# ScalarE copies the second transposed tile of x before the first reordered tile of x1

## What was changed

In the steps that have a step s+2, ScalarE's copy of the second transposed tile of x is moved ahead of the first reorder copy of x1. No other engine's program changes.

```diff
                 else:
                     gm_out(s + 1)
                     if has(s, 2):
-                        x_transposed(s + 2, (0,))
+                        x_transposed(s + 2, (0, 1))
                     x1_reorder(s + 1, 0)
-                    if has(s, 2):
-                        x_transposed(s + 2, (1,))
                     x1_reorder(s + 1, 1)
                     if has(s, 2):
                         x_transposed(s + 2, (2, 3))
```

## What the kernel has to compute

```python
# x: (128, 32, 512) float32
x = x + L0_ffn(L0_cond(x, cond, ...))   # per-sample mix of channels, then top-2-of-4 low-rank experts
x = x + L1_ffn(L1_cond(x, cond, ...))   # grouped 9-tap convolution over h, then 512x512 weight
                                        #   plus top-2-of-8 low-rank experts behind a small router
return x
```

## Baseline

| | before |
|---|---|
| median of 3 runs | 313.7 us |
| profiled execution | 313.72 us, span 312.0 us |
| TensorE matmul busy | 294.0 us (94%) |
| VectorE busy | 198.7 us (64%) |
| ScalarE busy | 124.6 us (40%) |
| GpSimd busy | 97.5 us (31%) |
| gather of x1 (xg<-x1d), issue to landing | 4.5 us and 3.5 us |
| chain that ended last | TensorE 71%, VectorE 11%, DMA 7%, ScalarE 4% |

### One profiled run, no edit

The page is one execution under the profiler, slowest core; times in us unless marked ns, Lnnn a source line. Parts: engine busy times, 40 slices in busy tenths (PEclk is TensorE's granted clock), DMA queues, the critical chain, the costliest instruction groups (busy, mean ns, idle before and its releaser), DMA issues.

```text
span 312.0 us, 6202 instructions
## 1 busy us (share of the span) xinstructions
PE 294.0 (94%) x2015; PEld 241.7 (77%) x2015; DVE 198.7 (64%) x503; ACT 124.6 (40%) x261; POOL 97.5 (31%) x127
## 2 busy tenths in 40 slices
PE   7899989989999999999999999999999999898993
PEld 6899867768887788778877887788777877576882
DVE  1469774643749474946494749474958555878784
ACT  4424545424822482248223822382238226111420
POOL 5255215114311421142114211422112316216660
PEclk9999999999999999999999999999999999999998
DMA  6868499796679375947694678466546880004886
GB/s 132 250 131 249 143 239 216 212 184 119 162 225 188 101 196 175 203 101 177 217 179 100 173 226 171 100 171 188 111 100 178 199 165 0 0 2 181 324 326 249
DMA packets 74024, 52.76 MB, mean 169 GB/s; under 512 B 44156, under 2 KB 61004, under 8 KB 74000
## 3 DMA queue, kind: packets, MB, share of 16 engines
q1 hardware_dynamic: 72752, 51.75, 64.9%
q10 hardware_dynamic: 848, 0.55, 0.7%
q0 software_dynamic: 400, 0.16, 0.3%
HBM read 35.67 MB, written 16.78 MB: 168 GB/s over the span
## 4 chain that ended last, share of the span: by engine, by line
PE 71%; DVE 11%; DMA 7%; ACT 4%; issue 4%; SPq 1%; POOL 0%; DVEq 0%; ACTq 0%; POOLq 0%
PE ps_g L1095 13%; PE ps_d L1095 12%; PE ps_a L1056 8%; PE ps_c L1230 7%; PE ps_a L1045 4%; PE ps_t L1246 4%; DMA xg<-x1d 4%; DMA x1d<-xq 3%; PE ps_d L1271 2%; PE ps_v L1068 2%; PE ps_d L1272 2%; ACT xT L555 2%; PE ps_d L1116 1%; PE ps_d L1438 1%; PE ps_d L1442 1%
## 5 line engine op out<-in xcount | busy, mean ns | idle before, releaser
L491 POOL TENSOR_TENSOR o1l<-o,o1h 128x512 fp32r<-128x512 f32 x30 | 39.3, 1311 | 153.3 <-ACT o L616 153.3
L1095 PE MATMUL ps_d<-wt_hi,o1h 128*128 128x336 f32 (+1 forms) x120 | 41.1, 342 | 0.3 <-DVE y_all L931 0.3
L1095 PE MATMUL ps_d<-wt_hi,o1l 128*128 128x336 f32 (+1 forms) x120 | 38.7, 323 | 0.0
L1095 PE MATMUL ps_d<-wt_lo,o1h 128*128 128x336 f32 (+1 forms) x120 | 38.6, 322 | 0.0
L604 ACT ACTIVATE xq<-y_all 128x512 f32 (+1 forms) x29 | 32.6, 1148 | 12.5 <-DVE y_all L931 7.9
L925 DVE TENSOR_TENSOR oT<-ps_c,biasT 128x512 f32<-128x512 f32 x32 | 21.9, 685 | 23.2 <-PE ps_c L1230 23.2
L1095 PE MATMUL ps_g<-wt_hi,o1h 128*128 128x336 f32 x112 | 35.7, 319 | 0.6 <-ACT tmp_all L631 0.4
L1095 PE MATMUL ps_g<-wt_hi,o1l 128*128 128x336 f32 x112 | 35.5, 317 | 0.0
L1230 PE MATMUL ps_c<-xg,cw 96*32 96x512 f32 x256 | 34.1, 605 | 1.4 <-DMA xg<-x1d 1.4
L1095 PE MATMUL ps_g<-wt_lo,o1h 128*128 128x336 f32 x112 | 35.4, 316 | 0.0
L1056 PEld LDWEIGHTS ps_a<-pm,xT 128*128 128x128 f32 x256 | 29.7, 192 | 0.6 <-ACT xT L555 0.5
(11 more groups left out here) (244 smaller groups left out, 590.8 us busy)
## 6 DMA issues: line engine op xcount, KB each, us to landing
xg<-x1d SPq DMA_DIRECT2D x64, 254.0 KB, 4.5
xg<-x1d SPq DMA_DIRECT2D x32, 256.0 KB, 3.5
x1d<-xq SPq DMA_DIRECT2D x30, 256.0 KB, 3.2
xs<-in_x_dram SPq DMA_DIRECT2D x6, 1024.0 KB, 6.0
out_dram<-xT SPq DMA_DIRECT2D x16, 256.0 KB, 2.2
out_dram<-xg SPq DMA_DIRECT2D x16, 256.0 KB, 2.1
y_all<-in_x_dram SPq DMA_DIRECT2D x1, 1024.0 KB, 8.3
y_all<-in_L_ffn_weight_dram SPq DMA_DIRECT2D x1, 1024.0 KB, 6.5
```

The source lines that it names most:

```text
L491: pool.tensor_tensor(lo, o1[t % 2][:, :, :], hi.bitcast(fp32), ALU.subtract).then_inc(s_o1l, 1)
L1095: last = T.matmul(bank[:, 0:columns], a[:, Q - 1 - q, :], w[:, q, first:first + columns], start=(q == 0 and n == 0), stop=(q == Q - 1 and ...
```

## Measured

The kernel now needs 1.1% less time.

The changed kernel takes 309.73 us (median of 14 runs, 308.9 to 313.25) against 313.66 us (median of 14, 312.57 to 317.89). The ratio is 0.9894, with a 95% interval of 0.9862 to 0.9926.

The account below looks back on a forecast made before the run. TensorE, busy 94% of the span, was taken as the bound; five waits of 0.65 to 0.7 us removed sum to 3.2 to 3.5 us, nothing taken back, giving 310.4 us, 8 times in 10 between 309.3 and 312.3.

Parts of the forecast that it names:

- TensorE's wait for one PSUM bank: Fourth tile's transposes of a later x need ScalarE's copy of the second; TensorE's idle 0.65 us there goes.
- ScalarE merely fills idle time: ScalarE's moved copy runs while it waited 0.86 us for VectorE's x1 before the first reorder, so it loses nothing.
- The size of one step: TensorE's wait before the fourth tile's transposes, priced at 0.65 to 0.7 us in each step.
- How many steps: Five steps turn a later x; five of TensorE's seven waits of this kind were taken to lie there.
- The later store: First reorder's store and gather come about 0.5 us later, off the path: convolution 13 us after issue, gather lands in 4.5.
- the strongest way to a slower kernel: Later first store holds up third reorder copy, ScalarE falls behind five times 0.5 us: 316.2 us; slower by over 0.5%: 0.03.
- ScalarE's slack: Past the bank wait TensorE comes 0.65 us sooner; ScalarE's 0.95 us of idle time there takes it up.

## Review

### Why the prediction was right, and what one step is worth

**The main cause.** The gain is TensorE's wait for one PSUM bank, once in each step that transposes a later x. The chain of work that ended last shows it. Before, it left TensorE for ScalarE's copy and came back:

```profile
140.54 0.45 PE ps_a L1045 x4
140.99 0.59 ACT xT L555
141.59 0.04 issue
141.63 0.66 PE ps_a L1045 x4
142.29 0.23 PE ps_d L1271
```

After, it stays on TensorE, which does both tiles in one piece:

```profile
138.81 0.87 PE ps_a L1043 x8
139.68 0.24 PE ps_d L1269
```

From the start of the third tile's transposes to the delta behind the fourth it was 142.29 - 140.54 = 1.75 us and is 139.68 - 138.81 = 0.87 us. The difference is 0.88 us, and the loop's steps lost 0.87 us in length: 31.48 to 30.61 us. Four such steps, and the first one with a part of it, make 3.7 to 4.2 us; the medians, 313.66 and 309.73 us, lie 3.9 us apart.

**Whether it is that wait and not ScalarE's pace or the stores.** The prediction said that ScalarE merely fills idle time. Putting TensorE's fourth transposes two places later, with ScalarE's order and the stores left as before, gave 309.52 us (ratio 0.9878) and 30.60 us in a loop step. Both orders together gave 30.59 us, so the two remove one wait and do not add up. Putting two reorder copies ahead of the copy instead of one made the wait 1.65 us and the step 32.48 us. So the same wait accounts for the step's length in both directions.

**The size of one step.** The prediction took 0.65 to 0.70 us for it, the idle time in the matmul row before the fourth transposes. It is 0.87 us. The row shows four transposes as 0.60 us, but that is how long until the last one's modelled end; the next matmuls start 0.44 us after the first when nothing holds them, as the chain's pieces of 0.44 and 0.45 us show. The idle time counted from the modelled end leaves that overlap of 0.16 us out; the other 0.06 us is not taken apart here. In this place the weight load's row came closer, with 0.89 us of idle time before the same transposes. It is no rule either: with the third transposes moved ahead of the third delta it shows 0.22 us of waiting for the copy in each step, about as much as the 0.24 us of waiting for VectorE that it showed at that delta without the move, and yet the steps became 0.27 us shorter. The Trainium skill, in "Perfetto Trace Analysis", section "Identifying the Most-Contended Engine", calls matmul busy time a poor measure of how close a kernel is to the roofline, because pipelined matmuls look smaller in a trace. This trace agrees that the row misleads, but here the other way: 0.60 us is shown for four transposes that follow each other at 0.44 us.

**How many steps.** Five were counted, and five have the gain, but step 1 had less of it in the changed kernel's profile: 30.8 us against 31.0. With the new order in step 1 alone it took 30.3 us. The difference is a gather that landed late in the changed kernel's profile, so that TensorE waited 0.60 us for it:

```profile
98.71 1.06 PE L1228 MATMUL ps_c<-xg,cw 96*32 96x512 f32 x8 [0.60 <-DMA xg<-x1d]
```

So the sum is four times 0.87 us, 3.5 us, and 0.2 to 0.7 us from step 1: 3.7 to 4.2 us, where 3.2 to 3.5 were forecast. The medians lie 3.9 us apart, and the ratio's middle, 0.9894, is 3.3 us; the interval holds both sums. That this middle falls on the forecast is in part luck: a step of the loop is worth 0.2 us more than it was priced at, and the first one gave less than the others, where all five were counted alike. Of the 4.7 us between the two profiled spans, 0.7 us lies ahead of the first step that has the change. That is a difference between executions: no edit here acts ahead of that step, and across the ten kernels' profiles it starts anywhere between 72.6 and 74.1 us.

**The later store.** The prediction held it to be off the path, with 13 us between the issue of a gather and its convolution against 4.5 us to land, and named as the strongest way to a slower kernel that the later first store holds up the third reorder copy. In the loop's steps it is off the path: in the changed kernel no reorder copy waits for a store there, and putting the copy of the third tile first as well, which moved that store later again, left steps 3 to 5 at 30.60 us and cost 0.3 us in step 2 alone. In step 1 it is on the path. There the third reorder copy waited 1.35 us for the first store, where it had not waited before, and the chain of work that ended last runs through both to the late gather:

```profile
78.98 3.65 DMA x1d<-xq
82.71 0.57 ACT xq L604
...
85.04 4.13 DMA x1d<-xq
...
91.01 7.65 DMA xg<-x1d
```

The 3.65 us are the first store, the copy behind them is the third reorder, the 4.13 us are the store of the fourth, and the gather is that of the second tile, which the program issues only when the stores of the third and the fourth have landed, behind a 1 MB load of x that is issued at 89.33. The prediction checked only the gather directly behind the first store. So the mechanism that it named for a slower kernel is there in one step of the five, and took back most of that step's gain. In each of the six traces with ScalarE's new order in step 1 the third reorder copy waits for the first store in that step, by 0.4 to 1.35 us, and in none of the four without it; TensorE then waits for the gather in four of the six, by 0.4 to 0.7 us. Why the gather took 7.65 us to land, and whether the load slows it, was not tried.

**ScalarE's slack.** The prediction counted on 0.95 us of idle time to take up TensorE's lead. That was needed almost whole: the idle time before the first copy behind the reorders (line 630) fell from 0.95 us to nothing in the row.

### What to carry to other kernels

A copy that frees a PSUM bank which TensorE waits for belongs ahead of a copy that nobody waits for soon, above all where the second one itself waits for a third engine; or the reader of the bank can be moved behind other work, which here was worth the same. Price a wait of TensorE by the distance from start to start, with and without it, and not by the idle time that the matmul row shows; the distance without it can be read, before the change, from like instructions that nothing holds up, here two times 0.44 us. Where two orders remove the same wait, count it once.

### What the runs showed of the hardware

The granted clock fell from 2.4 to 1.2 GHz for a short time in some executions and not in others, and also in one of two kernels in stretches that look alike. With the copies of the second and the third tile both ahead of the reorder copy, two windows near the end of the span read so (window, length, busy us of TensorE, weight loads, VectorE, ScalarE and GpSimd, granted clock, DMA share, GB/s):

```profile
274.00:278.00 4.00, 2.48 (x14) 1.61 (x12) 3.90 (x7) 1.58 (x3) 2.86 (x4) 1.00 0.01 4
278.00:282.00 4.00, 3.97 (x13) 3.17 (x13) 2.48 (x4) 0.00 (x0) 0.97 (x1) 0.57 0.40 151
```

The same two windows with the changed kernel's order and TensorE's fourth transposes moved behind those of o:

```profile
274.00:278.00 4.00, 2.44 (x14) 1.67 (x13) 3.68 (x7) 1.58 (x3) 2.86 (x4) 1.00 0.00 0
278.00:282.00 4.00, 4.00 (x20) 3.27 (x20) 3.37 (x6) 1.09 (x2) 1.18 (x2) 1.00 0.51 191
```

TensorE was busy 2.48 and 2.44 of 4 us, and the clock then fell in one (a mean of 0.57, a mix of the two levels) and not in the other. The spread of the times goes with the mean clock: of the changed kernel's 14 executions the eight with a mean clock of 0.997 or more took 308.9 to 309.79 us, the six with 0.989 to 0.995 took 310.65 to 313.25 us.
